# Second attention: GpSimd takes the third head's bias in five instead of four of sixteen steps

### What is the reference?

```python
scores = jnp.einsum('bhqd,bhkd->bhqk', q, k) * scale
scores = scores + _tisa_bias(amplitudes, sharpness, offsets, s)[None]
weights = jax.nn.softmax(scores, axis=-1)
attn = jnp.einsum('bhqk,bhkd->bhqd', weights, v)
```

### Which lines change?

In each pair of group and batch the step (half 0, kt 2) joins `BY_POOL`, except in the first pair, where `by_pool` leaves out half 0. In these steps VectorE no longer adds the bias of head 3 in PSUM, ScalarE no longer waits for that, and GpSimd does one more multiplication of 128x512. The loaded columns of the third head's exponentiated table (`THIRD_FROM` to `THIRD_TO`) stay as they are; the new step reads within them.

```diff
@@ -1001,7 +1001,7 @@
     PROBS = 8
     THIRD, FOURTH = GH - 2, GH - 1
 
-    BY_POOL, THIRD_FROM, THIRD_TO = ((0, 1), (0, 3), (1, 5), (1, 7)), S - HALF + P, S + 3 * P
+    BY_POOL, THIRD_FROM, THIRD_TO = ((0, 1), (0, 2), (0, 3), (1, 5), (1, 7)), S - HALF + P, S + 3 * P
```

### Where does the old version spend its time?

How to read it: one execution, slowest core, us unless ns; L and a number is a source line. 1 busy time by engine, 2 the same in 40 slices (tenths; PEclk the granted TensorE clock), 3 DMA queues, 4 the chain that set the end, 5 groups by cost and what they waited for, 6 DMA issues and landing times. The chain is left out here.

```text
span 2131.7 us, 37883 instructions
## 1 busy us (share of the span) xinstructions
PE 1951.8 (92%) x12223; PEld 1128.9 (53%) x12223; DVE 1184.9 (56%) x2130; ACT 1378.3 (65%) x1586; POOL 804.1 (38%) x704
## 2 busy tenths in 40 slices
PE   6989999999946699999999999968899999999998
PEld 5722333333342488888888888856622222222255
DVE  4511135345667623433333332337599999999967
ACT  5689999999923133233233233226699999999934
POOL 2000111111110242443342443211078888988922
PEclk9999999999965699999999999989899999999999
DMA  6744234444110520211202220229845434363012
GB/s 197 237 108 70 46 74 90 90 79 87 44 41 5 223 101 28 87 45 69 92 21 92 90 85 26 85 111 332 286 66 117 84 57 117 58 151 66 13 78 71
DMA packets 76901, 203.66 MB, mean 96 GB/s; under 512 B 13068, under 2 KB 28174, under 8 KB 74600
## 3 DMA queue, kind: packets, MB, share of 16 engines
q1 hardware_dynamic: 68632, 181.51, 31.8%
q0 software_dynamic: 6816, 18.62, 2.6%
q10 hardware_dynamic: 1248, 0.92, 0.2%
HBM read 338.84 MB, written 60.03 MB: 187 GB/s over the span
## 5 line engine op out<-in xcount | busy, mean ns | idle before, releaser
L1326 PE MATMUL psum<-A_qa,A_ka 50*128 50x512 f32 x2048 | 409.0, 468 | 22.8 <-DVE A_qa L1413 6.2
L1326 PEld LDWEIGHTS psum<-A_qa,A_ka 50*128 50x128 f32 x2048 | 177.0, 186 | 471.4 <-DVE A1f_probs L1423 242.9
L2513 PE MATMUL psum<-e_w_high,e_xT 128*128 x1136 | 386.8, 402 | 3.8 <-DVE e_xT L2463 3.8
L1547 POOL TENSOR_TENSOR A1f_probs<-A1f_probs,A1f_bias 128x512 f32<-128x512 f32 x256 | 327.5, 1291 | 81.3 <-ACT A1f_probs L1378 80.9
L1423 DVE SCALAR_TENSOR_TENSOR A1f_probs<-psum,A1f_bias 128x1024 f32<-128x1024 f32 x256 | 311.6, 1217 | 23.6 <-PE psum L1326 20.0
L2470 DVE TENSOR_TENSOR e_hT<-psum,e_hT 128x1024 fp32r<-128x1024 f32 x71 | 86.9, 1224 | 421.7 <-ACT e_hT L2434 421.7
L1366 ACT ACTIVATE A0f_probs<-psum 128x1024 f32<-128x1024 f32 x256 | 313.9, 1226 | 3.5 <-PE psum L1326 3.5
L1378 ACT ACTIVATE A0f_probs<-psum 128x1024 f32<-128x1024 f32 x256 | 316.1, 1235 | 0.0
L1345 PE MATMUL psum<-A1f_probs,v 128*32 128x512 f32 x2048 | 274.1, 606 | 17.5 <-POOL A1f_probs L1547 16.5
L1370 ACT ACTIVATE A1f_probs<-A1f_probs 128x1024 f32<-128x1024 f32 x256 | 273.9, 1070 | 4.7 <-DVE A1f_probs L1423 3.7
L1345 PE MATMUL psum<-A0f_probs,v 128*32 128x512 f32 x2048 | 274.3, 608 | 0.0
(11 more groups left out here) (292 smaller groups left out, 2627.2 us busy)
## 6 DMA issues: line engine op xcount, KB each, us to landing
e_w_raw<-in_experts SPq DMA_DIRECT2D x73, 3072.0 KB, 11.7
qk_parts<-L_part SPq DMA_DIRECT2D x64, 512.0 KB, 4.0
A_qa<-qk_parts SPq DMA_DIRECT2D x192, 128.0 KB, 4.2
A_ka<-qk_parts SPq DMA_DIRECT2D x192, 128.0 KB, 6.3
om<-results SPq DMA_DIRECT2D x16, 512.0 KB, 7.5
A1f_bias<-tables SPq DMA_DIRECT2D x16, 384.0 KB, 7.7
A1f_bias<-tables SPq DMA_DIRECT2D x16, 320.0 KB, 10.3
L_x<-in_x SPq DMA_DIRECT2D x8, 512.0 KB, 7.6
```

The costliest lines, as they stand in the source:

```text
L1326: mm = e.matmul(ps[:, side * HALF:(side + 1) * HALF], self.qk.ka[rows, s, pair, kt * P:(kt + 1) * P].bitcast(FP32R), self.qk.qa[rows, s, p ...
L1547: e.tensor_tensor(fourth, fourth, self.bias_of(*w[1:], slice(self.FOURTH, GH)).rearrange("p h q -> p (h q)"), ALU.mult).then_inc(self.mult ...
L2513: mm = e.matmul(out, left[part].bitcast(FP32R), moving.bitcast(FP32R), start=start and i == 0, stop=stop and i == 2)
```

### What were the times without the change?

| | us |
|---|---|
| time, median of 3 runs | 2131.14 (2129.84 to 2132.89) |
| span of the profiled execution | 2131.7 |
| busy in the span: PE / DVE / ACT / POOL | 1951.8 / 1184.9 / 1378.3 / 804.1 |
| busy in the 40 us from 1720 to 1760, inside the second attention: PE / DVE / ACT / POOL | 37.37 / 39.05 / 39.89 / 36.40 |
| granted TensorE clock in that stretch | 1.00 |

### What was predicted before the run?

ScalarE was taken to pace most steps, GpSimd the stretch from (1, 5) to (0, 7); 15 x 1.25 = 18.8 us on 2131.1 gave about 2150 us. Predicted: 2149 us, between 2142 and 2154 us.

### Faster or slower?

New time over old: 1.0069, so slower.

The changed kernel takes 2144.82 us (median of 4 runs, 2143.32 to 2147.71), the kernel before 2130.49 us in the runs beside it: 14.3 us more, a ratio of 1.0069 with a 95% interval of 1.0055 to 1.0083, which is 11.7 to 17.7 us. The profiled execution has a span of 2145.9 us, against 2131.7 us before.

The account below looks back on a forecast made before the run.

Parts of the forecast that it names:

- GpSimd's unbroken work from (1, 5) to (0, 3): GpSimd, idle before (1, 5), works without a break until the products of (0, 3); a twelfth multiplication of 1.29 us joins.
- the 0.44 us by which the ten steps from (1, 5) to (0, 7) exceed ScalarE's pace: From (1, 5) to (0, 7), ten steps need 18.94 us instead of 18.5 us; GpSimd was said to hold ScalarE there.
- The 0.685 us that VectorE is spared: VectorE's relief in step (0, 2), claimed to gain nothing because TensorE, waiting for GpSimd, hands over scores no sooner.
- The way to a faster kernel that the prediction named: Rival: VectorE's load causes the 0.44 us a pair; relief gives back 6.6 us, time 2124.5 us; chance of faster 0.05.
- nothing gives the delay back: After (0, 7): ScalarE can't do a step in under 1.85 us, and GpSimd has no backlog to shorten at (1, 5).
- Each of the 15 pairs ends 1.25 us later: Each pair with the new step ends its step (0, 7) about 1.25 us later, 18.8 us in all.
- the 14.06 us of the chain: GpSimd's time from (1, 5) to the products of (0, 3): 11 multiplications, 1.28 us each; ScalarE would need 12.95 us.
- The term of the pairs: The forecast's sum over the pairs with the new step: 15 x 1.25 = 18.8 us.

### Why was the prediction right, and where a term of it was too large?

The main cause of the longer time is one multiplication of 1.29 us more in a chain on GpSimd that had next to no idle time to take it up. At the end of the chain TensorE's products with V wait for GpSimd, and the scores of a step four later stand behind these products in TensorE's order. With that multiplication alone added to the kernel before, in the same step and with VectorE's work untouched, the kernel took 2147.9 us, 17.6 us more than the 2130.31 us beside it (the interval is 12.6 to 20.2 us), and the same two steps of a pair grew to 2.37 and 2.48 us, from 1.85 and 1.88 us. Steps are named (half, kt); a pair has 16 of them, and ScalarE starts one every 1.85 us where nothing holds it.

- **GpSimd's unbroken work from (1, 5) to (0, 3) holds this stretch, so that one more piece in it lengthens the pair: right.** The trace of the kernel before has the products of (0, 3) 0.23 us late on GpSimd's account; after the change they are 0.75 us late, and those of (0, 2) 0.67 us. The same multiplication put into step (1, 2), with steps behind it in which GpSimd waits for ScalarE, cost 0.08 us in most pairs instead of 1.1 us.
- **All of the 0.44 us by which the ten steps from (1, 5) to (0, 7) exceed ScalarE's pace of 1.85 us is GpSimd's doing: not shown.** In no run did GpSimd reach the end of this chain earlier than in the kernel before, so what a shorter one would give back is open. The kernel before has these rows:

```profile
1727.79 1.23 DVE L1423 SCALAR_TENSOR_TENSOR A1f_probs<-psum,A1f_bias 128x1024 f32<-128x1024 f32 x1
...
1728.93 0.71 DVE L1478 STREAM_TRANSPOSE A1f_squares<-psum 128x512 f32<-128x512 f32 x1
...
1729.67 0.25 DVE L1480 RECIPROCAL A1f_rec<-A1f_squares 128x16 f32<-128x16 f32 x1
...
1729.84 1.16 DVE L1423 SCALAR_TENSOR_TENSOR A1f_probs<-psum,A1f_bias 128x1024 f32<-128x1024 f32 x1
...
1731.04 1.06 ACT L1370 ACTIVATE A1f_probs<-A1f_probs 128x1024 f32<-128x1024 f32 x1
```

  In step (0, 3), 1.99 us long, VectorE goes through its transpose without a break and ends at 1729.84 + 1.16 = 1731.00 us, and ScalarE starts (0, 4) at 1731.04 us. So in that step it is VectorE's work that ends last.
- **The 0.685 us that VectorE is spared are worth nothing: right.** With the relief alone, the bias of the third head left out of that step, the kernel took 2131.69 us, a ratio of 1.0 (0.999 to 1.0009). VectorE waited 0.75 us for TensorE's scores in its place. The way to a faster kernel that the prediction named, in which the relief gives back the 0.44 us a pair, is thereby excluded; the transposes themselves were in no run taken off VectorE.
- **Behind the chain nothing gives the delay back: right.** In the means over the pairs no step is shortened by more than 0.03 us. GpSimd enters 14 of the 15 chains after an idle time of 0.56 to 0.58 us, as before; ahead of the one that begins in pair 14 it has none in either kernel.
- **Each of the 15 pairs ends 1.25 us later, 18.8 us in all: the direction was right and the size too large.** The traces show 1.11 us a pair (31.23 against 30.12 us) and 16.6 us over the 15 pairs. The new multiplication moved the following starts by 1.24 us (1734.01 to 1735.25). But the chain of before was not quite without a break. In the kernel before, the timeline has these rows of GpSimd's step (0, 2), of ScalarE's (0, 3) and of GpSimd's (0, 3):

```profile
1729.80 1.29 POOL L1547 TENSOR_TENSOR A1f_probs<-A1f_probs,A1f_bias 128x512 f32<-128x512 f32 x1
...
1730.02 1.00 ACT L1378 ACTIVATE A1f_probs<-psum 128x1024 f32<-128x1024 f32 x1
...
1731.16 1.29 POOL L1546 TENSOR_TENSOR A1f_probs<-A1f_probs,A1f_third 128x512 f32<-128x512 f32 x1
```

  The two of GpSimd start 1.36 us apart, not 1.24 us, since ScalarE's exponential of the third head in (0, 3) only ended at 1730.02 + 1.00 = 1731.02 us. This wait of 0.12 us took up a part of the new multiplication: 1.24 - 0.12 = 1.12 us, and 1.11 us were measured. In 14 of the 15 pairs these two lie 1.30 to 1.38 us apart. Dividing the 14.06 us of the chain by its 11 multiplications had hidden it: the 1.28 us that come out are an average over the wait, over the last one, whose start lies 1.44 us ahead of the products, and over neighbours that follow without a wait, 1.24 to 1.25 us apart.

  One pair shows the sum without the wait. In pair 12 GpSimd also clears a buffer of the next stage inside the chain, in the kernel before too:

```profile
1907.62 0.77 POOL L2655 MEMSET f_bias_raw<- 128x768 f32 x1
...
1909.56 2.54 POOL L1547 TENSOR_TENSOR A1f_probs<-A1f_probs,A1f_bias 128x512 f32<-128x512 f32 x2
...
1910.41 1.00 ACT L1378 ACTIVATE A1f_probs<-psum 128x1024 f32<-128x1024 f32 x1
...
1912.04 1.30 POOL L1546 TENSOR_TENSOR A1f_probs<-A1f_probs,A1f_third 128x512 f32<-128x512 f32 x1
```

  There the exponential of (0, 3) has ended at 1911.41 us, 0.63 us before GpSimd comes to it, and nothing is left to take the new multiplication up. The pair was already longer than its neighbours, 30.53 us, and with the change it takes 31.77 us: 1.24 us more, the full distance of two multiplications.
- **The time: 2144.82 us measured, 2149 us predicted, 2142 to 2154 us the range.** The term of the pairs explains about 2 us of the 4. The rest lies outside the 15 pairs, and its cause was not found. In six traces, of kernels whose programs do not differ before the second attention, its first exponential started anywhere from 1536.01 to 1541.06 us, the kernel before being the latest of them and the changed kernel 2.2 us ahead of it. The measured difference has an interval of 11.7 to 17.7 us, and the 16.6 us of the pairs lie in it.

### What carries over to other kernels?

An engine with idle time on average (GpSimd was busy for 36.40 of 40 us in this stage) can still be the one that sets the pace over a part of a period. Follow it from its last idle time to the instruction that waits for it, count its work in that stretch against the pace of the engine that sets the rest, and put new work behind the place where the backlog is gone. Before pricing one more piece of work in such a chain, look at the distance of each two neighbours in it: a distance above the usual one is slack that the new work takes up first.

An engine that issues in order passes such a delay on to work that does not depend on it, here from the products to the scores of a step four later; relief on the engine behind it became nothing but a wait.

### What did the runs show of the hardware?

GpSimd takes 1290 ns for a multiplication of 128x512 f32 with a table read backwards and 1294 ns with a block of 128 ones repeated four times, so in these runs these two patterns of the second operand cost the same within 4 ns. Neighbours without a wait start 1.24 us apart, 0.05 us less than the length of one. The Trainium skill has 4497 ns for an addition of 2048 f32 elements in "GPSIMD Engine Reference", 3.1 Elementwise; a quarter of that is, as an estimate, 1124 ns, somewhat less than the 1290 ns that this trace shows for 512; the trace's figure is the one used.

The start of the second attention moved by 5 us between traces of programs that are alike up to there, a third of what this change costs. The lengths of the pairs repeat within some hundredths of a microsecond (31.15 to 31.18 us for twelve of the sixteen pairs of the changed kernel), and so they carry the comparison far better than the two spans.
